# First two FFN weights of a ternary-quantised block: two comparison tensors made into one ternary tensor, with one PE product a block in place of two

**Profiler page.** One profiled execution on the slowest core, in us unless ns is written; L12 is line 12 of the kernel. 1 busy time (PEld: TensorE's weight loads), 2 busy tenths in 40 slices (PEclk: granted clock), 3 DMA queues, 4 the chain that ended last, 5 costly groups with the idle time before them and its releaser, 6 DMA issues.

```text
span 230.8 us, 4478 instructions
## 1 busy us (share of the span) xinstructions
PE 225.7 (98%) x1434; PEld 182.8 (79%) x1434; DVE 188.0 (81%) x400; ACT 126.2 (55%) x232; POOL 121.9 (53%) x141
## 2 busy tenths in 40 slices
PE   7998999999999999999999999999999999999995
PEld 7897898888977789758977699758977798769574
DVE  2799999889899989799898989799879946684353
ACT  2487566654755455556445746555455745455461
POOL 1260766689626732576435841574436922565350
PEclk9999999999999999999999999999999999999999
DMA  6984450000415040511215040603123040200202
GB/s 193 346 293 148 125 174 12 0 6 1 90 25 159 1 91 3 118 64 36 55 31 151 0 91 0 182 0 67 24 59 123 0 94 1 91 4 0 91 0 91
DMA packets 17661, 17.54 MB, mean 76 GB/s; under 512 B 1136, under 2 KB 17392, under 8 KB 17648
## 3 DMA queue, kind: packets, MB, share of 16 engines
q1 hardware_dynamic: 17104, 16.85, 26.1%
q10 hardware_dynamic: 544, 0.52, 0.7%
HBM read 7.41 MB, written 4.19 MB: 50 GB/s over the span
## 4 chain that ended last, share of the span: by engine, by line
PE 85%; DVE 9%; issue 2%; ACT 1%; POOL 1%; ACTq 0%; DVEq 0%; POOLq 0%
PE a_bank L348 32%; PE up L464 31%; PE d_bank L489 16%; DVE xn L865 3%; PE up L525 2%; DVE stats L846 1%; DVE hid L992 1%; PE d_bank L512 1%; DVE zw_lo L871 1%; PE up L504 1%; PE a_bank L489 1%; DVE xs L998 1%; DVE xT_lo L871 1%; PE up L505 1%; DVE x2T_lo L871 1%
## 5 line engine op out<-in xcount | busy, mean ns | idle before, releaser
L1216 POOL TENSOR_TENSOR hid_lo<-hid,hid_hi 128x512 f16<-128x512 f32 x39 | 50.7, 1309 | 24.5 <-ACT hid_hi L692 24.5
L464 PE MATMUL up<-x2T_hi,w12T 128*128 128x512 f32 x176 | 54.0, 425 | 0.0
L992 DVE TENSOR_TENSOR hid<-up,gate 128x512 f32<-128x512 f32 (+1 forms) x48 | 32.9, 686 | 18.3 <-ACT gate L682 16.2
L464 PE MATMUL up<-x2T_lo,w12T 128*128 128x512 f16 (+1 forms) x176 | 46.6, 383 | 0.0
L682 ACT ACTIVATE gate<-up 128x512 f32<-128x512 f32 x40 | 23.9, 597 | 36.2 <-PE up L464 36.1
L865 DVE TENSOR_SCALAR xn<-xs,mv,rstd 128x256 f32<-128x256 f32 (+1 forms) x64 | 40.8, 719 | 2.6 <-POOL rstd L1201 2.3
L1223 POOL TENSOR_TENSOR at_lo<-sc_sq,at_hi 128x512 fp32r<-128x512 f32 (+1 forms) x16 | 18.4, 1162 | 40.2 <-ACT at_hi L674 40.2
L464 PEld LDWEIGHTS up<-x2T_hi,w12T 128*128 128x128 f32 x176 | 31.9, 189 | 7.9
L464 PEld LDWEIGHTS up<-x2T_lo,w12T 128*128 128x128 f16 (+1 forms) x176 | 15.8, 109 | 20.5 <-issue 11.2
L692 ACT ACTIVATE hid_hi<-hid 128x512 fp32r<-128x512 f32 x40 | 25.1, 627 | 9.8 <-DVE hid L992 9.6
L348 PE MATMUL a_bank<-zw_hi,xT_hi 128*128 128x256 f32 (+2 forms) x88 | 28.1, 319 | 0.4 <-DVE zw_lo L871 0.3
(11 more groups left out here) (142 smaller groups left out, 451.0 us busy)
## 6 DMA issues: line engine op xcount, KB each, us to landing
xs<-in_L_attn_x_dram SPq DMA_DIRECT2D x7, 512.0 KB, 3.6
out_dram<-xs SPq DMA_DIRECT2D x7, 512.0 KB, 3.2
w_n<-turned SPq DMA_DIRECT2D x24, 128.0 KB, 2.7
wat<-turned SPq DMA_DIRECT2D x20, 128.0 KB, 2.7
w_n<-in_L_ffn_w_dram SPq DMA_DIRECT2D x2, 640.0 KB, 6.8
w_n<-in_L_ffn_w_dram SPq DMA_DIRECT2D x1, 704.0 KB, 8.1
wat<-in_L_attn_w_attn_dram SPq DMA_DIRECT2D x1, 512.0 KB, 4.5
xs<-in_L_attn_x_dram SPq DMA_DIRECT2D x1, 256.0 KB, 3.2
```

The lines of the kernel that those rows point to most:

```text
L464: last = pe.matmul(up_bank[n % 2][g][:, :], w[:, k, c, :], part[:, k, :], start=(lows == 0 and k == 0), stop=(lows == 1 and k == KD - 1))
L992: dve.tensor_tensor(hid[rows, n % 2, :], up_bank[n % 2][1 if n < HC else 0][rows, :], gate[rows, n % 2, :], ALU.mult).then_inc(hid_ready, 1)
L1216: pool.tensor_tensor(o, i, h.bitcast(F32), ALU.subtract).then_inc(hid_lo_ready, 1)
```

**Old kernel.**

- time, median of 3: 233.13 us (232.85 to 233.29)
- profiled execution: 232.81 us, span 230.8 us
- PE busy: 225.7 us (98%)
- DVE busy: 188.0 us (81%)
- ACT busy: 126.2 us (55%)
- POOL busy: 121.9 us (53%)
- PE in the chain that ended last: 85%
- DVE in that chain: 9%
- granted clock of PE: 1.00

**Task.**

```python
def _quantize(w):
    gamma = jnp.mean(jnp.abs(w))
    return jnp.clip(jnp.round(w / (gamma + EPS)), -1.0, 1.0)

def _L0_ffn_ref(x, w1, w2, w3):          # w1, w2: 704 x 256, w3: 256 x 704
    x1 = x @ _quantize(w1).T
    x2 = x @ _quantize(w2).T
    return (sigmoid(x1) * x2) @ _quantize(w3).T

x = x + attn(layernorm(x), w_attn, w_o)  # squared ReLU of banded scores, windows of 128
x = x + _L0_ffn_ref(layernorm(x), w1, w2, w3)
```

**Patch.** For w1 and w2, without their tails, DVE now makes `below` first, and then one fused instruction, (w > t) - below, writes the ternary value itself into `above12`. PE turns these blocks with one product each; the two blocks of the tails, and all blocks of w3, keep their two products. The fused instruction stands where the second comparison stood, and it waits for the first through the semaphore `ternary_ready`, which counts as before.

```diff
--- before.py
+++ after.py
@@ -196,7 +196,7 @@
         def ternary_blocks(n):
             lo, hi = fill_range(n)
             if n < len(FILLS12):
-                return [(above12[:, c, k * P:(k + 1) * P], below12[:, c, k * P:(k + 1) * P])
+                return [(above12[:, c, k * P:(k + 1) * P], below12[:, c, k * P:(k + 1) * P] if c == 2 * HC else None)
                         for k, c in (divmod(i, NCH) for i in range(lo, hi))]
             return [(above3[:, k, c * P:(c + 1) * P], below3[:, k, c * P:(c + 1) * P])
                     for c, k in (divmod(i, KD) for i in range(lo, hi))]
@@ -501,8 +501,9 @@
                         pe.wait_ge(prep_drained, before[-1] + 1)
                     for q, (hi, lo) in enumerate(ternary_blocks(n)):
                         o = FILL_BANKS[n][:, q * P:(q + 1) * P]
-                        pe.matmul(o, hi, ident_bf[:, :], start=True, stop=False)
-                        last = pe.matmul(o, lo, nident_bf[:, :], start=False, stop=True)
+                        last = pe.matmul(o, hi, ident_bf[:, :], start=True, stop=lo is None)
+                        if lo is not None:
+                            last = pe.matmul(o, lo, nident_bf[:, :], start=False, stop=True)
                     last.then_inc(prep_full, 1)
 
             def compose(bk, lhs, rhs):
@@ -1010,6 +1011,15 @@
                         dve.tensor_scalar(t[rows, c:c + 1], abs_total[rows, w:w + 1], sign * half_mean, sign * half_eps,
                                           ALU.mult, ALU.add).then_inc(thr_ready, 1)
 
+            def ternary(w, compared):
+
+                cs = slice(w * HC, (w + 1) * HC)
+                dve.wait_ge(ternary_ready, compared - 1)
+                dve.scalar_tensor_tensor(out=above12[:, cs, :].rearrange("p c d -> p (c d)"),
+                                         in0=w12_n[:, cs, :].rearrange("p c d -> p (c d)"), scalar=thr[:, w:w + 1],
+                                         in1=below12[:, cs, :].rearrange("p c d -> p (c d)"), op0=ALU.is_gt,
+                                         op1=ALU.subtract).then_inc(ternary_ready, 1)
+
             def compare(out, src, t, c, op):
                 dve.tensor_scalar(out, src, t[:, c:c + 1], None, op).then_inc(ternary_ready, 1)
 
@@ -1048,18 +1058,18 @@
             thresholds(0, slice(TAIL, P))
             z_low(0, (1,))
             dve.wait_ge(thr_ready, 4)
-            compare(above12[:, 0:HC, :], w12_n[:, 0:HC, :], thr, 0, ALU.is_gt)
+            compare(below12[:, 0:HC, :], w12_n[:, 0:HC, :], nthr, 0, ALU.is_lt)
             u_low(0)
             x_low(1)
             dve.wait_ge(caps_ready, 4)
             mask(0, 0)
             thresholds(1, slice(0, TAIL))
-            compare(below12[:, 0:HC, :], w12_n[:, 0:HC, :], nthr, 0, ALU.is_lt)
+            ternary(0, 2)
             mask(0, 1)
             dve.wait_ge(thr_ready, 8)
-            compare(above12[:, HC:2 * HC, :], w12_n[:, HC:2 * HC, :], thr, 1, ALU.is_gt)
+            compare(below12[:, HC:2 * HC, :], w12_n[:, HC:2 * HC, :], nthr, 1, ALU.is_lt)
             z_low(1)
-            compare(below12[:, HC:2 * HC, :], w12_n[:, HC:2 * HC, :], nthr, 1, ALU.is_lt)
+            ternary(1, 4)
             add_half(0, 0)
             half_stats(0, 0)
             add_half(0, 1)
```

**Predicted.** DVE was taken to set the pace up to the first FFN product: 1.2 us more on DVE delays it about 1.1 us, PE's savings are lost, so 233.13 + 1.1 makes 234.2 us, range 233.3 to 234.8 us.

**Effect.** The edit hardly moved the run time (+0.31%).

| | before | after |
|---|---|---|
| time, median of 16 runs each | 232.93 us (232.50 to 233.83) | 233.63 us (233.45 to 234.09) |
| profiled execution | 232.81 us, span 230.8 us | 233.75 us, span 232.0 us |

The ratio is 1.0031, with a 95% interval of 1.0021 to 1.0041: 0.70 us slower. One run of the experiment on PE's part alone, further down, took 319.1 us at a granted clock of 0.66 and is left out of its ratio; the granted clock was 1.00 in all the others.

The account below looks back on a forecast made before the run.

Parts of the forecast that it names:

- the main cost: On DVE, two plain comparisons become fused instructions, 0.6 us more each; first FFN product about 1.1 us later.
- The price of the fused instruction: On DVE, 1.0 ns a column as in the masks, about 1.45 us for 1280 columns against 0.87 us plain.
- PE's saved products mostly turn into waiting: On PE before the turn at 33.33 us, 20 products fewer, about 1.1 us less work, becomes waiting for DVE.
- The way: DVE sets the pace to the last normalised block, then runs gapless to the turned sequence's low part at 36.94 us.
- the 1.2 us: DVE's extra time in all, 0.6 us for each of the two fused instructions, ahead of the first FFN product.
- the 0.15 us: Between DVE's low part done at 36.94 us and PE's first FFN product at 37.09 us.
- 38.15 us: Forecast end of DVE's low part of the turned sequence when DVE is 1.2 us late.
- the bound for the other side: If fused costs no more than plain, first FFN product gains 0.15 us at most, about 233.0 us; no-change chance 0.13.

Follow-up runs that it names:

- PE's part alone: Against the changed kernel, DVE makes the two plain comparisons again while PE keeps one product a block of w1 and w2; 232.38 us, ratio 0.9986.
- second comparison: The changed kernel itself, unaltered, run once more beside fresh runs of the kernel before; 233.64 us against 232.53 us, ratio 1.0047.

**Why the prediction was right, and where its sum was off.**

The prediction was 1.1 us slower, 234.2 us; measured were 0.70 us slower, 233.63 us, and 1.11 us slower in a second comparison. The direction holds, and so does the main cost, DVE's fused instructions ahead of the first FFN product. How the delay gets there and one term of the sum did not come out as predicted.

- **The main cause: the fused instruction costs DVE 0.67 us more than the comparison it replaces, twice, on the path to the first FFN product.** Measured from the first mask of sequence 0 (the mask is DVE's step that keeps the positive scores inside the band; the work ahead of it is the same in both kernels), that product came 1.12 us later with DVE's part of the change alone, all second products on PE kept (so that nothing is taken from PE), and with the whole change 1.14 us later. The time rose by 1.35 us in that run (ratio 1.0055, 1.0038 to 1.0073).
- **The price of the fused instruction was right.** From the masks (fused instructions too, 0.68 us for 512 columns and 0.55 us for 384) I had worked out 1.45 us for 1280 columns. It is recorded with 1.53 us, and the next instruction starts 1.46 us behind it; the plain comparison has 0.87 us and 0.79 us. The Trainium skill, VectorE: DVE Perf Modes, section on the perf-mode tier table, gives `tensor_scalar`, which reads one tensor from SBUF, twice the rate of `tensor_tensor`, which reads two, in fp32. The trace agrees for the fused instruction, which reads two as well: 1.46 against 0.79 us for the same 1280 columns, a fixed part included.
- **That PE's saved products mostly turn into waiting was right.** PE stood still 0.39 us before the normalised blocks in the changed kernel, and about 0.2 us more before the first FFN product, where it had come without a stop before. With the second products of these blocks taken away and DVE left with its plain comparisons (so that nothing subtracts `below` there), the first FFN product moved by 0.19 us only, and the time by about 0.3 us (ratio 0.9986, 0.9973 to 0.9999), though 1.1 us of PE's work was gone.
- **The way was only half told.** The prediction let the 1.2 us add up along DVE's own order. The first half goes another way: the fused instruction puts off the second mask of sequence 0 by 0.67 us, the mask frees the bank into which PE writes the second half of z of sequence 1 (z is what its scores are made from; PE waited 0.70 us there), and DVE comes to wait for that half before it can take its low part. Only the second half adds up on DVE itself. With w1 alone made ternary the product came 0.46 us later, which leaves 0.68 us for w2's instruction.
- **A slack was missed.** In the kernel before, DVE waits 0.18 us for PE's attention product behind the last comparison. The sum on the path is 0.67 + 0.66 - 0.18 = 1.15 us, and 1.14 us were seen. The prediction came from 1.2 to 1.1 us by a wrong reason: it took off the 0.15 us by which DVE's low part ended ahead of PE's first FFN product (and has 38.15 us where 36.94 + 1.2 makes 38.14). But that distance is no slack: it is 0.14 to 0.15 us in all seven traces, with either kernel and in every experiment. That the sum came to the same 1.1 us is luck of that term. It also makes the bound for the other side, a fused instruction at no extra cost, too narrow: with PE's part alone the product moved by 0.19 us, and not by 0.15 us at most.
- **What the sum left out: the time outside the span.** Device time less span is 1.75 us (median) in the changed kernel, and 1.97 us in the 34 runs of the kernel before beside the experiments. With DVE's part alone, which has all 20 products again, it is 1.94 us; with PE's part alone it is 1.75 us, and with w1 alone, ten products fewer, 1.75 us too. With ten or twenty products fewer all 64 runs lie within 1.69 to 1.81 us, while with all products they scatter from 1.70 to 2.83 us. So the removed products do give 0.2 us in the median, by taking that scatter away, but outside the stretch that the profile shows. With it the sum is 1.14 - 0.22 = 0.92 us, which lies inside the intervals of both comparisons (0.49 to 0.96 us, and 0.77 to 1.42 us); the prediction's 1.1 us lies inside the second and just outside the first. In the second comparison, though, the span itself grew by 1.4 us, more than the 1.14 us of the traces. What happens in the time outside the span no run here shows, nor why ten products fewer do as much as twenty.

Open stays the rest of 0.2 us between 0.92 us and either measurement, 0.70 and 1.11 us. The changed kernel had the same median in both comparisons, and the kernel before moved by 0.4 us, so scatter of its runs may explain it; that was not shown.

**What to carry to other kernels.**

Taking work from the engine with the highest busy share gains little where that engine is fed just in time by another: look for what becomes ready right ahead of its next step, and price the change there. A fused instruction that reads two tensors is no free replacement for a plain one: here it took 1.46 us for 0.79 us, and the change traded PE work that was worth 0.19 us within the span for a delay of 1.12 us. Follow the delay through every engine that it passes, since a mask that frees a bank, or an idle of 0.18 us, decides how much of it arrives.

**What the runs showed of the hardware that was not expected.**

DVE and POOL hold each other up, and in both directions. In the kernel before, w2's comparison with the upper threshold took 1.70 us at 23.55 us, and the same comparison of w1, at 18.07 us, took 0.88 us. Beside the longer one POOL had its own subtraction under way:

```profile
...
23.28 1.29 POOL L1223 TENSOR_TENSOR at_lo<-sc_sq,at_hi 128x512 fp32r<-128x512 f32 x1 [5.61 <-ACT at_hi L674]
...
27.75 0.92 POOL L1264 TENSOR_SCALAR below<-w_n,nthr 128x256 bf16<-128x256 f32 x1
...
```

The subtraction ends at 24.57 us, and the comparison at 25.25 us. In the changed kernel it is POOL's subtraction that grows:

```profile
...
23.34 1.69 POOL L1233 TENSOR_TENSOR at_lo<-sc_sq,at_hi 128x512 fp32r<-128x512 f32 x1 [5.61 <-ACT at_hi L675]
...
27.48 2.20 POOL L1274 TENSOR_SCALAR below<-w_n,nthr 128x256 bf16<-128x256 f32 x1
...
```

1.69 us in place of 1.29 us, having begun while the fused instruction ran (to 23.88 us); and its comparison for the tail took 2.20 us, under the second fused one, where 0.92 us had done before. With the second mask moved ahead of the first fused instruction, the two POOL subtractions took 3.92 us in place of 2.29 us, and a fused instruction 2.21 us in place of 1.54 us. The Trainium skill, GPSIMD Engine Reference, Key points, says that the two share their way to SBUF and get in each other's way when VectorE reads two SBUF inputs or runs in a two-port mode. The lengths above agree with it. The low parts and masks, which read one of their tensors from PSUM, kept to lengths of 0.65 to 0.71 us for 512 columns in all of these runs, also where POOL worked beside them.

The other thing is the time outside the span: with all the products it scatters from 1.70 to 2.83 us, with a median of 1.97 us, and without ten or twenty of them it keeps to 1.75 us within 0.06 us.
